# Second tile's first scores read the first tile's key buffer; the copy of its last keys given up; orders searched anew

## The chip, the cores and the metric

The kernel runs on all 8 cores of one Trainium2 chip. Every core computes one of the 8 sequences of the batch by the same program, with no traffic between cores. The metric is the device time in microseconds of the slowest core, taken as the median of several runs. The engines of a core are called by the profile's names: PE (matrix products), DVE and ACT (both can read the accumulation banks psA, psB, psC and psT that PE writes), POOL (can't read them), and SP, which only issues transfers. PEld is the loading of the stationary operand into PE.

## The reference

For each sequence of 256 tokens of width 128, all in fp32:

```python
x = _layernorm(x + _L0_attn_ref(x, ...))            # full attention, 16 heads of 64
y = x
for i in range(6):                                  # _L0_ffn_ref
    y = attn_layer(shift_tokens(y), Wqkv[i], q_scale[i], k_scale[i], Wo[i]) + y
    y = ffn_layer(shift_tokens(y), ln_g[i], ln_b[i], W1[i], b1[i], W2[i], b2[i]) + y
x = _layernorm(x + y)

# attn_layer: q, k are normalised per head, scaled, turned by rotary tables; windows of 32 tokens
bk2, bv2 = (look(bk), look(bv))                     # keys and values of the window before and of the own
sim = jnp.einsum('bhwie,bhwje->bhwij', bq, bk2) * QK_SCALE
sim = jnp.where(mask, -jnp.finfo(sim.dtype).max, sim)
attn = jax.nn.softmax(sim, -1)
out = jnp.einsum('bhwij,bhwje->bhwie', attn, bv2)
```

So the 32 queries of each window see 64 keys: 32 of the window before and 32 of their own.

## The kernel before

**Stages.** A first part (some 45 us) computes the full attention and the first norm. Then come six equal layers, numbered 0 to 5, and a last norm. In the layers the 256 tokens are two tiles of 128 (t = 0 and 1), each tile has four windows of 32, and the 16 heads are worked in two halves (h = 0 and 1) of four pairs. Tile 1 runs a fraction of a layer behind tile 0, so that most of the time both tiles are in work, and the beginning of a layer for tile 0 runs beside the end of the layer before for tile 1.

**One layer of one tile.** PE projects q, k (`project_qk`, L746, order q0, k0, q1, k1) and v (`project_v`, L752, two halves). ACT squares each projection (`square`, L980), DVE makes the rotary products (`rotate`, L1199 and L1201) and sums the squares (L1207), POOL adds the two products (`add`, L569), works out the norm (L575 to L589, with three small ACT operations, L1016 to L1020) and scales (`scale_qk`, L595). PE turns the result (`turn`, L758) into psT, and ACT stores it (`store_qk`: q by L989, k by L996 and L997). PE writes the mask into the score bank (`mask`, L771) and adds the scores (`score`, L782). DVE takes maxima and shifts (L1211, L1217), ACT takes the exponential (L1003), DVE sums (L1223), PE turns the weights P (L758), ACT stores them (L1009), PE weighs the values (`weigh`, L802), DVE divides (L1235), PE turns the context C, ACT stores it, PE multiplies by Wo (`project_out`, L820). DVE adds the residual (`residual`, L1241). Then the norm: PE centres (`deviations`, L722), ACT squares (L952) and makes a first guess of the deviation (L954, L956), DVE refines it (L1158, L1162, L1165) and normalises (L1172), PE turns (L726), DVE applies the gain (L1246). PE multiplies by W1 (`up`, L829, gates and factors), ACT applies GELU (L1027), DVE multiplies (L1253), PE multiplies by W2 (`down`, L838), and DVE makes the next input (`next_x`, L1263), for which the next layer's first projection of that tile waits.

**Keys.** `kT[t]` holds the turned keys of tile t for 8 pairs of heads. Each pair has two planes: head a's keys lie in rows 64a to 64a+63 of plane a, the rest stays zero. Tile 0 has 128 columns a plane; tile 1 has 160, in which the first 32 are a copy of tile 0's last 32 keys. ACT makes that copy in `store_qk` when it stores tile 0's k: for each of the two heads of a pair, L996 (64 rows by 4 pairs by 32 columns) and then L997 (64 rows by 4 pairs by 128 columns). With the copy, every window's score product takes one `[2, 64]` slice of its own tile's buffer as moving operand:

```python
key = WINDOW * max(i - 1 + t, 0)
mm = nc.tensor.matmul(looks(bank[WINDOW * i:WINDOW * i + WINDOW, 128 * c:128 * c + 128]), qT[t][...],
                      kT[t][:, HALF_PAIRS * h + c, :, key:key + LOOK], start=False, ...)
```

A score call issues 16 products (4 pairs c by 4 windows i). The stationary operand is 32 queries wide, so the four windows of one pair use four different 32-column groups of the array and write four different groups of 32 rows of the bank.

**Values.** ACT stores v into `V[t]` (`store_v`, L973), and SP lays it out by windows with small transfers (`lay_out_v`, 6 for tile 0, 8 for tile 1; `cross_v`, 2). `weigh` of half 0 waits for all of them.

**Order.** Every engine runs a written-out order. `over_beats` goes through beats; a layer is 8000 beats, tile 1 has 2292 beats (LAG) added, and tables of beats such as `PROJECT_QK[stage][tile][j]` say at which beat an engine issues a step. Only the order of the beats on one engine counts, the steps themselves wait on semaphores. Stage 0 is layer 0, stage 1 layers 1 to 4, stage 2 layer 5. Within a beat the calls go in the order of the `beat` function.

Of the kernel before, what the change touches and what calls it, by code (L numbers as in the profile page):

```python
# [21 lines left out]
PARTS = 128  # L22
# [3 lines left out]
PAIRS = HEADS // 2  # L26
# [4 lines left out]
WINDOW = 32  # L31
# [43 lines left out]
PROJECT_V = (  # L75
    ((-133, -80), (-2372, -1631)),
    ((901, 1414), (709, 1417)),
    ((1210, 2032), (-185, 35)))
TURN_QK = (
# [3 lines left out]
MASK = (  # L83
    ((-79, 579), (-962, 2254)),
    ((2583, 2952), (1505, 4032)),
    ((2100, 3505), (1411, 1618)))
SCORE = (
    ((125, 1330), (-156, 3099)),
    ((3334, 3734), (2984, 4041)),
    ((2276, 3639), (1619, 2710)))  # L90
SHIFT = (
    ((-1448, -223), (2594, 3551)),
    ((2739, 5357), (4225, 5503)),
    ((3973, 6369), (4151, 4215)))
TURN_P = (
    ((597, 1935), (2035, 3336)),
    ((3744, 3828), (4024, 4344)),
    ((2714, 4033), (2712, 4091)))
PV = (
    ((1333, 2133), (3256, 5614)),  # L100
    ((3825, 4015), (4141, 5411)),
    ((2912, 4578), (3962, 7154)))
TURN_C = (
    ((2128, 2137), (3667, 6119)),
    ((4010, 5949), (4457, 6153)),
    ((4459, 6399), (4224, 7168)))
WO_AT = (
    ((2192, 2497), (6227, 6238)),
    ((6170, 6304), (6224, 6234)),
    ((5777, 9454), (7169, 7170)))  # L110
CENTRE = (
    (4482, 6293),
    (6430, 6478),
    (9464, 7177))
TURN_XN = (
    (5581, 6918),
    (6463, 6974),
    (9479, 7700))
UP = (
    ((5661, 5684), (7840, 7852)),  # L120
    ((6663, 6676), (7631, 7635)),
    ((9993, 10009), (7738, 9737)))
DOWN = (
    (6013, 8227),
    (6821, 7730),
    (12709, 11342))
SQUARE = (
# [3 lines left out]
STORE_V = (  # L131
    ((924, 2730), (612, 2447)),
    ((956, 2689), (946, 1565)),
    ((1682, 2139), (482, 500)))
STORE_QK = (
# [3 lines left out]
EXP = (  # L139
    ((4175, 5092), (3106, 3728)),  # L140
    ((3857, 4097), (3121, 3771)),
    ((2786, 3719), (1686, 1937)))
STORE_P = (
    ((4724, 5120), (3705, 3887)),
    ((3858, 5377), (3509, 4149)),
    ((2793, 3898), (1935, 1948)))
STORE_C = (
    ((5150, 5375), (4015, 5299)),
    ((5388, 5399), (4461, 4578)),
    ((3991, 4443), (2541, 2898)))  # L150
SQUARE_DEV = (
    (5931, 6644),
    (5829, 6521),
    (5203, 10162))
GELU = (
    (6167, 8160),
    (6263, 7659),
    (13755, 11466))
ROTATE = (
# [3 lines left out]
SUM_SQUARES = (  # L163
# [3 lines left out]
MAX = (  # L167
    ((-1558, -1342), (-177, 3393)),
    ((2735, 5303), (4219, 5496)),
    ((3871, 6366), (4151, 4211)))  # L170
SUM_WEIGHTS = (
# [1182 lines left out]
```

## Time and profile before

| what | value |
|---|---|
| median of 3 runs (lowest, highest) | 290.14 us (288.7, 290.24) |
| profiled execution: its time, and the span of its slowest core (core 6) | 292.47 us, 290.6 us |
| spans of the eight cores | 285.7 to 290.6 us |
| mean granted TensorE clock, core 6 | 0.998 |
| busy share of core 6: PE, PEld, DVE, ACT, POOL | 92%, 65%, 75%, 75%, 52% |
| one of layers 1 to 4, from first projection to first projection, core 6 | 38.9 us |

All times below are from core 6 of that execution, counted from its span's start. A row of a timeline gives start, duration (from the start of the first to the end of the last of a merged group), engine, line, operation, output and input by name, the count, and in brackets the idle time before it and what ended it. A PE row's duration holds the way through the array, so the next group can start before it ends: the pace of PE is read from start to start.

### The profile page before, as it was taken

The page shows a single profiled execution, that of the slowest core. Times are in us where ns is not written, and L with a number is a line of the kernel's source. Part 1 is how long each engine was busy: PE and PEld are TensorE (multiplying, and loading weights), DVE is VectorE, ACT ScalarE, POOL GpSimd, SP SyncE. Part 2 cuts the span into 40 slices and gives each one's busy share as a digit, 9 for nine tenths or more (in the row PEclk, how much of TensorE's full clock was granted, in tenths as well). Part 3 has the DMA queues.
Part 4 walks back from the last instruction along what each step waited for, and adds up shares of the span by engine and source line. Part 5 has one row for each costly group of instructions (what it writes and reads, how often), then busy time and mean ns, then how long its engine had stood idle before and what let it go on. Part 6 is the DMA issues. An engine that isn't in the chain of part 4 may idle for free.

```text
span 290.6 us, 7499 instructions; the slowest of 8 cores (285.7 to 290.6 us)
## 1 busy us (share of the span) xinstructions
PE 268.0 (92%) x2775; PEld 188.9 (65%) x2792; DVE 219.2 (75%) x484; ACT 217.0 (75%) x528; POOL 149.9 (52%) x213
## 2 busy tenths in 40 slices
PE   7999998989899998999998999989999999989983
PEld 5575673358675577755686565867557776557983
DVE  0168836987679996699977789877999669886655
ACT  2298946896669986779877699866999668897464
POOL 9400074998027992068950479801699206895020
PEclk9999999999999999999999999999999999999999
DMA  6899900225200756003863007650058100184000
GB/s 131 241 303 287 307 21 0 65 62 145 96 2 10 195 143 239 11 2 86 222 181 134 2 18 224 182 199 0 2 130 231 36 0 2 45 233 128 3 0 18
DMA packets 18036, 31.52 MB, mean 108 GB/s; under 512 B 2896, under 2 KB 4688, under 8 KB 18000
## 3 DMA queue, kind: packets, MB, share of 16 engines
q1 hardware_dynamic: 17856, 31.01, 37.6%
q8 instruction: 22, 0.36, 0.6%
q14 instruction: 14, 0.11, 0.1%
q10 hardware_dynamic: 144, 0.04, 0.1%
HBM read 19.89 MB, written 0.13 MB: 69 GB/s over the span
## 4 chain that ended last, share of the span: by engine, by line
PE 59%; ACT 14%; DVE 10%; POOL 9%; issue 5%; DMA 2%; SPq 0%; DVEq 0%; ACTq 0%; POOLq 0%
PE psT L758 8%; PE psC L820 5%; PE psA L746 5%; POOL arena L569 5%; PE psB L802 4%; PE psB L782 4%; PE psC L758 4%; PE psA L782 3%; PE psC L662 3%; PE psB L746 3%; PE psC L752 3%; ACT L889 2%; DMA arena<-qkw_dram 2%; ACT arena L980 2%; POOL arena L595 2%
## 5 line engine op out<-in xcount | busy, mean ns | idle before, releaser
L569 POOL TENSOR_TENSOR arena<-arena 128x512 f32<-128x512 f32 x48 | 61.2, 1275 | 74.2 <-DVE arena L1201 74.1
L595 POOL TENSOR_TENSOR arena<-arena,rn 128x512 f32<-128x512 f32 x48 | 50.0, 1045 | 2.4
L758 PE MATMUL psT<-ident,arena 128*128 128x128 f32 x288 | 42.4, 276 | 2.2 <-POOL arena L595 2.0
L758 PEld LDWEIGHTS psT<-ident,arena 128*128 128x128 f32 x288 | 32.2, 141 | 15.8 <-POOL arena L595 6.3
L889 ACT ACT_TABLE_LOAD x25 | 32.1, 1283 | 1.6 <-PEq L1345 1.2
L1207 DVE TENSOR_REDUCE n<-arena 128x8 f32<-128x512 f32 x48 | 31.6, 677 | 0.6 <-ACT arena L980 0.5
L997 ACT COPY kT<-psT 64x512 f32<-64x512 f32 x48 | 27.8, 580 | 1.9 <-PE psT L758 1.7
L746 PE MATMUL psA<-wqkv,XS 128*128 128x512 f32 x48 | 25.6, 618 | 1.9 <-DVE XS L1263 1.5
L746 PE MATMUL psB<-wqkv,XS 128*128 128x512 f32 x48 | 25.1, 608 | 0.6 <-DVE arena L1201 0.6
L820 PEld LDWEIGHTS psC<-arena,rest 128*128 128x128 f32 x192 | 23.2, 192 | 2.6 <-issue 2.6
L752 PE MATMUL psC<-wqkv,XS 128*128 128x512 f32 x48 | 24.5, 593 | 0.1
L820 PE MATMUL psC<-arena,rest 128*128 128x128 f32 x192 | 24.4, 276 | 0.0
L1199 DVE TENSOR_TENSOR arena<-psA,tables 128x512 f32<-128x512 f32 x24 | 16.5, 686 | 9.4 <-ACT arena L980 9.4
L565 POOL TENSOR_TENSOR tables<-rotary,scales 128x512 f32<-128x512 f32 x6 | 7.4, 1277 | 27.2 <-DVE Vs L1092 27.2
L1223 DVE TENSOR_REDUCE sums<-arena 128x8 f32<-128x512 f32 x24 | 16.3, 679 | 5.0 <-ACT arena L1003 4.9
L989 ACT COPY arena<-psT 128x512 f32<-128x512 f32 x24 | 14.0, 584 | 5.7 <-PE psT L758 5.6
L980 ACT ACTIVATE arena<-psA 128x512 f32<-128x512 f32 x24 | 14.2, 594 | 5.2 <-PE psA L746 5.2
L1009 ACT COPY arena<-psC 128x512 f32<-128x512 f32 x24 | 14.0, 585 | 5.2 <-PE psC L758 4.7
L1003 ACT ACTIVATE arena<-arena 128x512 f32<-128x512 f32 x24 | 15.2, 634 | 3.1 <-DVE arena L1217 2.9
L1199 DVE TENSOR_TENSOR arena<-psB,tables 128x512 f32<-128x512 f32 x24 | 16.5, 686 | 0.3
L980 ACT ACTIVATE arena<-psB 128x512 f32<-128x512 f32 x24 | 14.4, 599 | 2.9 <-PE psB L746 2.8
L1009 ACT COPY arena<-psT 128x512 f32<-128x512 f32 x24 | 14.0, 588 | 3.2 <-PE psT L758 3.0
(125 smaller groups left out, 603.2 us busy)
## 6 DMA issues: line engine op xcount, KB each, us to landing
wqkv<-wqkv_dram SPq DMA_DIRECT2D x36, 256.0 KB, 4.4
Vw<-arena SPq DMA_DIRECT2D x72, 128.0 KB, 2.4
rest<-rest_dram SPq DMA_DIRECT2D x12, 256.0 KB, 3.8
rest<-rest_dram SPq DMA_DIRECT2D x6, 341.0 KB, 5.6
Vw<-arena SPq DMA_DIRECT2D x24, 64.0 KB, 2.0
rest<-rest_dram SPq DMA_DIRECT2D x6, 192.0 KB, 3.7
scales<-scales_dram SPq DMA_DIRECT2D x1, 768.0 KB, 13.9
arena<-vw_dram SPq DMA_DIRECT2D x2, 256.0 KB, 8.5
```

Of the source, the lines that this page charges most:

```text
L569: nc.gpsimd.tensor_tensor(qs[t][j], qs[t][j], qc[t][j % 2], ALU.add).then_inc(added[t], 1)
L595: nc.gpsimd.tensor_tensor(heads(qs[t][j]), heads(qs[t][j]), rn[t][:, HALF_HEADS * j:HALF_HEADS * j + HALF_HEADS].unsqueeze(2) .to_broadcas ...
L746: nc.tensor.matmul(psAB[t][j % 2][:, :], XS[:, l, tokens(t)], wqkv[:, l % 2, at:at + HALF], start=True, stop=True).then_inc(proj_done[t], 1)
L752: nc.tensor.matmul(psC[t][:, :], XS[:, l, tokens(t)], wqkv[:, l % 2, at:at + HALF], start=True, stop=True).then_inc(projv_done[t], 1)
L758: mm = nc.tensor.transpose(bank[:, 128 * c:128 * c + 128], source[:, 128 * c:128 * c + 128], ident[:, :])
L820: mm = nc.tensor.matmul(psC[t][:, 0:128], rest[:, l % 2, WO + DIM * c:WO + DIM * c + DIM], cT[t][:, c, :], start=c == 0, stop=c == PAIRS - 1)
L889: nc.scalar.preload_act_table_set(name)
L980: nc.scalar.activation(squares[t][j % 2], psAB[t][j % 2][:, :], ACT.Square).then_inc(squared[t], 1)
L997: last = nc.scalar.copy(kT[t][rows, chunks, a, front[t]:front[t] + PARTS], source[rows])
L1009: nc.scalar.copy(dst, bank[:, :].rearrange("p (c t) -> p c t", t=PARTS)).then_inc(stored, 1)
L1199: nc.vector.tensor_tensor(heads(qc[t][j % 2]), heads(bank[:, :]), cos.unsqueeze(1).to_broadcast([PARTS, HALF_HEADS, HEAD]), ALU.mult).then ...
L1207: nc.vector.tensor_reduce(n2[t][:, HALF_HEADS * j:HALF_HEADS * j + HALF_HEADS], heads(squares[t][j % 2]), AX.X, ALU.add).then_inc(summed[t ...
```

## The change

`kT[1]` loses its first 32 columns; both key buffers are now 128 columns a plane. Tile 0's `store_qk` no longer makes the copy (L996), and tile 1's score product of window 0 is issued as two products with the same queries: one reads tile 0's last 32 keys, the other tile 1's first 32, each over both planes. All other windows read as before. The semaphores and waits are the same: `score` of tile 1 already waited for both tiles' keys, and tile 0's `store_qk` already waited for tile 1's scores of the layer before. The memset of `kT[1]` is shorter. All order tables are new, and some steps of the first part change places (one value projection before one q/k projection; three stores on ACT; DVE's small steps, with the making of the bf16 constants earlier). The core of the diff, with the order tables that the prediction speaks of:

```diff
 PROJECT_QK = (
-    ((-4459, -197, -116, -113), (-2406, -2386, -2267, -2179)),
-    ((337, 514, 555, 903), (300, 302, 711, 1416)),
-    ((-49, 491, 595, 1222), (-208, -193, -184, 26)))
+    ((-4690, -1696, -725, 548), (-3033, -2916, -1275, -1012)),
+    ((205, 654, 1126, 1288), (495, 501, 670, 693)),
+    ((329, 389, 808, 1426), (-648, -647, -235, 47)))
 PROJECT_V = (
...
-    ((901, 1414), (709, 1417)),
+    ((754, 2653), (615, 873)),
...
 MASK = (
...
-    ((2583, 2952), (1505, 4032)),
+    ((2720, 2859), (1294, 4063)),
...
 TURN_P = (
...
-    ((3744, 3828), (4024, 4344)),
+    ((3338, 3743), (4063, 4179)),
...
 WO_AT = (
...
-    ((6170, 6304), (6224, 6234)),
+    ((6348, 6356), (6414, 6416)),
...
 UP = (
...
-    ((9993, 10009), (7738, 9737)))
+    ((9632, 9716), (7421, 7427)))
 SQUARE = (
...
-    ((-1213, 28, 944, 1571), (781, 864, 954, 1486)),
+    ((149, 180, 934, 1249), (368, 373, 425, 460)),
...
 STORE_V = (
...
-    ((956, 2689), (946, 1565)),
+    ((1029, 2671), (407, 832)),
...
 MAX = (
...
-    ((2735, 5303), (4219, 5496)),
+    ((4164, 4384), (4184, 5007)),
...
 SUM_WEIGHTS = (
...
-    ((5357, 6302), (5420, 5887)),
+    ((4385, 4731), (4997, 5231)),
...
 RESID = (
...
-    (7760, 6408),
+    (7280, 6222),
...
-        front = (0, WINDOW)
-        kT = [sb(f"kT{t}", [PARTS, PAIRS, 2, front[t] + PARTS]) for t in range(TILES)]
+        kT = [sb(f"kT{t}", [PARTS, PAIRS, 2, PARTS]) for t in range(TILES)]
...
                     for i in range(BLOCKS):
-                        key = WINDOW * max(i - 1 + t, 0)
-                        mm = nc.tensor.matmul(looks(bank[WINDOW * i:WINDOW * i + WINDOW, 128 * c:128 * c + 128]), qT[t][:, HALF_PAIRS * h + c, WINDOW * i:WINDOW * i + WINDOW],
-                                              kT[t][:, HALF_PAIRS * h + c, :, key:key + LOOK], start=False, stop=c == HALF_PAIRS - 1, skip_group_check=True)
+                        scores = looks(bank[WINDOW * i:WINDOW * i + WINDOW, 128 * c:128 * c + 128])
+                        query = qT[t][:, HALF_PAIRS * h + c, WINDOW * i:WINDOW * i + WINDOW]
+                        keys = [kT[k][:, HALF_PAIRS * h + c, :, :] for k in range(TILES)]
+                        if t == 1 and i == 0:
+                            pieces = ((slice(0, WINDOW), keys[0][:, :, PARTS - WINDOW:PARTS]), (slice(WINDOW, LOOK), keys[1][:, :, 0:WINDOW]))
+                        else:
+                            key = WINDOW * max(i - 1, 0)
+                            pieces = ((slice(0, LOOK), keys[t][:, :, key:key + LOOK]),)
+                        for at, moving in pieces:
+                            mm = nc.tensor.matmul(scores[:, :, at], query, moving, start=False, stop=c == HALF_PAIRS - 1, skip_group_check=True)
                 mm.then_inc(scored[t], 1)
...
                 for a in range(2):
                     rows = slice(64 * a, 64 * a + 64)
-                    if t == 0:
-                        nc.scalar.copy(kT[1][rows, chunks, a, 0:WINDOW], source[rows, :, PARTS - WINDOW:PARTS])
-                    last = nc.scalar.copy(kT[t][rows, chunks, a, front[t]:front[t] + PARTS], source[rows])
+                    last = nc.scalar.copy(kT[t][rows, chunks, a, :], source[rows])
                 last.then_inc(stored, 1)
```

CENTRE for stage 1, tile 1 is 6478 in both.

## Rows read from the trace of the kernel before

**Rows 1.** Busy time by stretch: length; busy PE, PEld, DVE, ACT, POOL; clock, DMA share, GB/s.

```profile
48.77:72.19 23.42, 20.88 (x235) 13.18 (x238) 20.23 (x34) 18.28 (x44) 21.58 (x32) 1.00 0.32 80
133.00:171.90 38.90, 36.77 (x420) 26.23 (x423) 32.61 (x69) 31.27 (x72) 21.81 (x33) 1.00 0.42 117
```

**Rows 2.** Groups by line and form: shapes, count, busy us, mean ns, idle before.

```profile
L997 ACT COPY kT<-psT 64x512 f32<-64x512 f32 x48 | 27.8, 580 | 1.9 <-PE psT L758 1.7
...
L782 PE MATMUL psB<-kT,arena 128*32 128x128 f32 x384 | 13.0, 276 | 1.3 <-ACT kT L997 0.7
...
L996 ACT COPY kT<-psT 64x128 f32<-64x128 f32 x24 | 6.2, 257 | 1.9 <-PE psT L758 1.7
```

**Rows 3.** PE's timeline, 137.70 cut at 137.75, cut at 137.86, and uncut.

```profile
137.72 0.32 PE L782 MATMUL psA<-kT,arena 128*32 128x128 f32 x4
...
137.72 0.41 PE L782 MATMUL psA<-kT,arena 128*32 128x128 f32 x5
...
137.72 1.08 PE L782 MATMUL psA<-kT,arena 128*32 128x128 f32 x32
```

**Rows 4.** ACT's timeline: tile 0's second key store.

```profile
139.42 0.26 ACT L996 COPY kT<-psT 64x128 f32<-64x128 f32 x1 [0.23 <-PE psT L758]
...
140.34 0.58 ACT L997 COPY kT<-psT 64x512 f32<-64x512 f32 x1
```

**Rows 5.** PE's timeline: what precedes scores, in a middle layer and in the last.

```profile
140.09 1.02 PE L752 MATMUL psC<-wqkv,XS 128*128 128x512 f32 x2
141.04 1.08 PE L782 MATMUL psB<-kT,arena 128*32 128x128 f32 x32
...
261.90 1.08 PE L782 MATMUL psB<-kT,arena 128*32 128x128 f32 x32 [0.36 <-ACT kT L997]
```

**Rows 6.** Waits of engines: engine line, releaser, total us, times, longest.

```profile
PEld psB L782 <- ACT kT L997: 6.1, 11, 0.8
```

**Rows 7.** PE's timeline: tile 0's projections around tile 1's centring.

```profile
125.12 1.02 PE L746 MATMUL psA<-wqkv,XS 128*128 128x512 f32 x2
125.98 0.47 PE L722 MATMUL psC<-centre,XR 128*128 128x128 f32 x2
126.29 1.02 PE L752 MATMUL psC<-wqkv,XS 128*128 128x512 f32 x2
```

**Rows 8.** ACT's timeline in the same stretch.

```profile
127.33 0.58 ACT L980 ACTIVATE arena<-psA 128x512 f32<-128x512 f32 x1
```

**Rows 9.** DVE's timeline: end of tile 1's scores, tile 0's norm.

```profile
150.22 0.69 DVE L1223 TENSOR_REDUCE sums<-arena 128x8 f32<-128x512 f32 x1 [0.77 <-ACT arena L1003]
...
151.25 0.59 DVE L1241 TENSOR_TENSOR XR<-psC,XS 64x128 f32<-64x128 f32 x2
152.94 0.69 DVE L1211 TENSOR_REDUCE nm<-psB 128x8 f32<-128x512 f32 x1 [1.10 <-PE psB L782]
...
153.80 0.68 DVE L1217 TENSOR_TENSOR arena<-psB,nm 128x512 f32<-128x512 f32 x1
154.40 0.26 DVE L1162 TENSOR_SCALAR rdev<-rdev,spread 128x1 f32<-128x1 f32 x1
```

**Rows 10.** PE's timeline in the same stretch.

```profile
151.05 0.60 PE L758 MATMUL psC<-ident,arena 128*128 128x128 f32 x4
151.79 1.08 PE L782 MATMUL psB<-kT,arena 128*32 128x128 f32 x32
...
155.36 0.33 PE L726 MATMUL psC<-ident,xn 128*128 128x128 f32 x1 [1.05 <-DVE xn L1172]
```

**Rows 11.** Tile 0's values: ACT, SP's issues, PE's first use.

```profile
135.02 0.60 ACT L980 ACTIVATE arena<-psB 128x512 f32<-128x512 f32 x1 [0.26 <-PE psB L746]
...
134.46 3.73 SPq L525 DMA_DIRECT2D Vw<-arena  x6
...
143.45 1.08 PE L802 MATMUL psA<-Vw,arena 128*32 128x128 f32 x32 [0.24 <-ACT arena L1009]
```

**Rows 12.** Transfers by name: count, KB each, median us from issue to landing.

```profile
Vw<-arena SPq DMA_DIRECT2D x72, 128.0 KB, 2.4
```

More of the change, by code:

```diff
@@ L99 @@
+    ((3338, 3743), (4063, 4179)),
+    ((2376, 3513), (3350, 4454)))
 PV = (
[L100 to L102 removed]
+    ((2038, 2164), (3380, 5523)),
+    ((3736, 4016), (4174, 4801)),
+    ((3428, 4864), (4438, 7255)))
 TURN_C = (
[L104 to L106 removed]
+    ((2147, 2192), (4381, 6163)),
+    ((3751, 6343), (4697, 6046)),
+    ((3597, 6964), (5586, 7256)))
@@ L107 @@
 WO_AT = (
-    ((2192, 2497), (6227, 6238)),
-    ((6170, 6304), (6224, 6234)),
-    ((5777, 9454), (7169, 7170)))
+    ((2725, 4591), (6385, 6439)),
+    ((6348, 6356), (6414, 6416)),
+    ((6121, 9548), (7257, 7260)))
 CENTRE = (
-    (4482, 6293),
-    (6430, 6478),
-    (9464, 7177))
+    (5002, 6705),
+    (6460, 6478),
+    (9578, 7293))
 TURN_XN = (
-    (5581, 6918),
-    (6463, 6974),
-    (9479, 7700))
+    (5619, 7028),
+    (6469, 7014),
+    (9598, 7310))
 UP = (
-    ((5661, 5684), (7840, 7852)),
@@ L149 @@
-    ((5388, 5399), (4461, 4578)),
-    ((3991, 4443), (2541, 2898)))
+    ((5499, 5659), (5797, 5882)),
+    ((3502, 5047), (5220, 5860)),
+    ((3642, 5666), (3662, 3678)))
 SQUARE_DEV = (
-    (5931, 6644),
-    (5829, 6521),
-    (5203, 10162))
+    (6671, 6361),
+    (7015, 6391),
+    (6050, 4699))
 GELU = (
-    (6167, 8160),
-    (6263, 7659),
-    (13755, 11466))
+    (7531, 7196),
+    (7469, 7229),
+    (11387, 9120))
 ROTATE = (
[3 rows of a table removed]
[3 rows of a table added]
 SUM_SQUARES = (
[3 rows of a table removed]
[3 rows of a table added]
 MAX = (
-    ((-1558, -1342), (-177, 3393)),
@@ L179 @@
+    ((4387, 5116), (5134, 5243)),
+    ((4450, 6686), (4423, 4453)))
 NORM_CTX = (
-    ((-223, 132), (3675, 5253)),
-    ((5364, 6328), (5982, 6134)),
-    ((6405, 6509), (4399, 4413)))
+    ((3810, 3828), (5004, 5424)),
+    ((4390, 6396), (5246, 5525)),
+    ((4458, 6690), (4438, 4453)))
 RESID = (
-    (5061, 6372),
-    (7760, 6408),
-    (6725, 4496))
+    (4095, 6283),
+    (7280, 6222),
+    (6890, 4705))
 NORMAL = (
-    (5929, 6768),
-    (8061, 6805),
-    (8195, 6610))
+    (5617, 6515),
@@ L191 @@
+    (7425, 7039),
+    (8058, 6855))
 GAIN = (
-    (5939, 7007),
-    (8084, 6986),
-    (9230, 7160))
+    (7158, 7142),
+    (7467, 7423),
+    (9293, 7003))
 HIDDEN = (
-    (5981, 7693),
-    (8329, 7361),
-    (9454, 7163))
+    (7622, 7525),
+    (7542, 7438),
+    (9544, 7258))
 OUT = (
-    (5987, 7740),
-    (8347, 7767),
-    (9460, 11567))
+    (7678, 7921),
+    (7811, 8050),
+    (9555, 7713))
 ADD = (
[3 rows of a table removed]
[3 rows of a table added]
 SCALE_QK = (
[3 rows of a table removed]
-LAST_CENTRE = (6004, 6929)
-LAST_SQUARE_DEV = (6116, 3856)
-LAST_NORMAL = (8374, 12139)
[3 rows of a table added]
@@ L214 @@
+LAST_CENTRE = (7466, 7546)
+LAST_SQUARE_DEV = (3922, 1631)
+LAST_NORMAL = (9344, 15002)
 LAST_TILES = (1, 0)
 GUARD = (
-    ((-6591, -2479), (40, 4166)),
-    ((3609, 5240), (3724, 4487)),
-    ((-369, 1316), (5832, 8780)))
+    ((-6099, -4572), (-2383, 5813)),
+    ((3499, 4671), (4595, 7639)),
+    ((3473, 4879), (4654, 5604)))
 GUESS_NORM = (
-    ((579, 2786), (1780, 2406)),
-    ((48, 2782), (970, 1815)),
-    ((813, 1983), (458, 497)))
+    ((1989, 2128), (739, 2922)),
+    ((509, 1818), (437, 1147)),
+    ((621, 1560), (-275, 239)))
@@ L240 @@
+    ((7403, 7423, 7425), (7027, 7036, 7037)),
+    ((7014, 7153, 7368), (5641, 6852, 6855)))
+LAST_DEV_STEPS = ((5624, 7699, 9209), (6581, 7142, 15001))
 LAY_OUT_V = (
-    (11392, 10221),
-    (5028, 2966),
-    (-2373, 2858))
+    (11168, 9108),
+    (3413, 1997),
+    (-3017, 2529))
 CROSS_V = (
-    9164,
-    2735,
-    -4978)
-LOAD_REST = (-2542, 4641, 5011, 5214)
-LOAD_WQKV = (10285, 10555, 10637, 10738, 10940, 10958)
+    9093,
+    1996,
+    -5345)
+LOAD_REST = (-4596, -4594, -3121, -3089)
@@ L251, in constants @@
+LOAD_WQKV = (9096, 9105, 9113, 9116, 10492, 10545)
 def constants():
```

113 lines of the change are left out of this document (54 added, 59 removed), and 46 rows, old and new, of tables (ADD, NORM_STEPS, ROTATE, SCALE_QK).

## The prediction

> **What bounds the kernel now.** I read the table of the page first: PE is busy for 92% of the span on core 6, no other engine for more than 75%. An average hides stages, so I cut the span. In a middle layer PE is busy for 36.77 of 38.90 us, DVE 32.61, ACT 31.27, POOL 21.81; in layer 0, between POOL's first addition and its last scaling of q and k, it is POOL that is packed, 21.58 of 23.42 us, and PE has room [rows 1]. So four layers go by PE, and the last by PE and chains. In those, time is won only by taking work from PE or by closing one of PE's few holes. Then the chain of waits and the timelines: which hole is where, and who ends it. The largest hole of a middle layer is 1.05 us, ahead of the turning of tile 0's normalised x, and DVE ends it [rows 10]. The other stretch that PE doesn't set lies after tile 1's centring, where ACT has a queue of steps to get through that begins at 127.33 [rows 8].
>
> **What the copy costs.** One copy of last keys is 257 ns as an instruction, against 580 for the main copy, 24 of them, 6.2 us of ACT in all [rows 2]. Back to back they cost less: the store that begins at 139.42 ends its second pair with an instruction that begins at 140.34 [rows 4]. That start is 0.92 us in; without the two copies it would be one main copy in, 0.58 us. So the store is 0.34 us shorter (2 times 0.17), twice a layer, 12 times in the run: 4.1 us of ACT.
>
> Do they lie on the path? The wait table looks promising: PE's weight loading waits 6.1 us in 11 places for that store [rows 6]. But PEld loads ahead while PE still works. In the middle layer the projection that stands before the scores begins at 140.09, the scores at 141.04, 0.95 us later [rows 5]; the same two records of 512 columns take 0.86 us before a centring (125.12 to 125.98) [rows 7]. The keys were stored by 140.34 + 0.58 = 140.92 [rows 4], when the projection was hardly through. So at most 0.09 us there is a wait, and I take 0: the engine has to change from whole-array to 32-column products at this point anyway. In the last layer PE itself stands idle for 0.36 us until the keys are stored [rows 5]; there the shorter store pays. I take 0.3 us for the last layer and 0.3 for layer 0. The bounds are 0 and the full 12 times 0.34 = 4.1 us. What hides the copies in the middle layers is PE's own queue; if that cover goes, they are worth 0.68 us a layer.
>
> **What the second product costs.** Each tile 1 score gets 20 products for 16, two records each: 40 records for 32, 12 such calls, 96 records more with as many weight loads, which on PEld lie beside the products. No row shows a product of 64 columns in a 32-column group, so I bound it. 32 records span 1.08 us, and one lasts 276 ns on average [rows 2, 3], so the last begins about 0.80 us after the first. But they don't follow evenly: four have begun by 137.75, 30 ns after the first, and only five by 137.86 [rows 3]. So they go in rounds of four, one for each column group, and eight rounds with seven steps take 0.80 us: 0.11 us a round of 128 columns. The split group gets the same number of columns, in rounds half as long (0.055 us) and twice as many.
>
> - Low bound: the groups stay independent, and it costs 0. Less than nothing is excluded: no column is saved.
> - High bound: the half rounds are not overlapped by the other groups, 4 pairs times 2 records times 0.055 = 0.44 us a call.
> - Between: every record costs the mean pitch, 0.80/31 = 0.026 us, 8 of them 0.21 us.
>
> I take 0.1 us: the rounds show independent groups, but the other three windows are issued behind both pieces and start and end a half round later or two. The trace has a word against the plain counting of instructions: four records in 30 ns [rows 3] is less than 10 ns apart. The Trainium skill, "TensorE: Matmul & The Clock Gate", Back-to-back issue gap, says that matmuls of up to 64 columns don't follow each other faster than some 25 ns. By that rule a call would grow by 8 times 25 ns, 0.2 us. The trace agrees with it only as a mean over the call, and contradicts it between column groups.
>
> **What the new orders do.** I sorted the beats of both tables on each engine. In the middle layers PE's order differs in three places, ACT's, DVE's and POOL's in a few more. Three matter.
>
> 1. Tile 0's q1 projection now follows the centring of tile 1 (before 555, centring 6478 + 2292 - 8000 = 770, v0 901; now v0 754, centring 770, q1 1126). ACT squares q1 at 127.33, right behind its norm operations, and a store, a table load, the k1 square and GELU queue behind it, then DVE's product and tile 1's next input [rows 8]. q1 would now take v0's place, 126.29 [rows 7]. A projection is squared about 1.1 us after its start, so at 127.4: about 0.05 us later. Bounds: 0 and 0.3.
>
> 2. In DVE's order tile 0's residual now stands ahead of tile 1's sum of weights (before 7712 and 7760, now 7289 and 7280). The residual waits for the last Wo product, and that moves too, behind the mask and the four turns of P (6356 behind 6355, 6355). Those turns and the mask take the 0.74 us from 151.05 to 151.79, in which some 0.09 are the change to 32-column products [rows 10]; so the Wo product and the residual come 0.65 us later, the latter at 151.9 for 151.25 [rows 9]. The sum, which ran in DVE's pause at 150.22, then comes after it, 0.59 + 0.60 us: DVE is free for the second maximum at about 153.1, not 152.94 [rows 9]. Behind the maximum are the shift, then the norm's second step at 154.40 [rows 9], then the turn at 155.36 for which PE already waits [rows 10]. So 0.15 us longer. A score1 that is 0.1 us longer hides in this, the larger counts. Bounds: 0.1 and 0.3.
>
> 3. The store of tile 0's v1 goes behind the squares of tile 1's q0 and k0 (now 2671 behind 2660, 2665). It can begin when the latter, from 135.02, is through, and ends near 136.1; SP's six issues took 3.73 us, and a transfer lands 2.4 us after its issue [rows 11, 12]. The last issue would be at 136.1 + 5/6 of 3.73 = 139.2, landed at 141.6. The first `weigh` is at 143.45 [rows 11]. I cost this at nothing, with 1.8 us of cover. If it goes, `weigh` of tile 0 is late, and PE's whole queue with it. SP's queue has nothing else behind it that is due sooner: cross_v and tile 1's layout, whose values come later.
>
> Moving the turn of q0 ahead of `up` and projv1 behind `down` fills the same holes with other work: 0. In layer 0 POOL's 32 steps are the same in number and POOL is packed: 0 beside the shorter stores. In the last layer both tiles' gates now go ahead of both factors (9632, 7421 + 2292 = 9713, then 9716, 9719), so that GELU of tile 1 doesn't wait: about 0.15 us less. In the first part PE and its DMA waits set the pace and nothing there is shortened: 0, with 0.3 us either way. The shorter memset is over long before the first layer.
>
> **The sum.** A middle layer: first score 0.1, second score with the longer DVE queue 0.15, projection 0.05: 0.30 us. Four of them 1.2 us. The projection once more at the start of layer 5: 0.05. Layer 0: two scores 0.2 less stores 0.3: -0.1. Last layer: 0.2 less 0.3 less 0.15: -0.25. Together +0.9 us on the profiled execution's span of 290.6 us and time of 292.47 us. That execution's time lay 2.3 us above the median of the runs; I add the same difference to the median: 290.14 + 0.9 = 291.0 us. Its own range, with 0 to 0.15 us a score and 0.3 either way in the first part, is 289.8 to 292.2.
>
> **The rivals.**
>
> - *Every record costs its pitch.* 0.21 us a call: a middle layer 0.21 + 0.21 + 0.05 = 0.47, four 1.9; layers 0 and 5 and the rest +0.1. Time 292.1. For it: the mean pitch. Against: the rounds. This is also what the skill's 25 ns would give.
> - *The pieces break the overlap* (the other side). 12 times 0.44 = 5.3, less 0.6 for stores, less 0.15, plus 0.25 for the projections: +4.8, 294.9. It decides from 0.2 us a call on: 12 times 0.2 = 2.4 less 0.6 is beyond half a per cent with the queue on DVE. For it: the two pieces share a group and its queries. Against: nothing else in the rounds is tied.
> - *The stores come onto the path.* All 12 times 0.34: -4.1, with +1.2 for scores and +0.45 for orders: -2.4, 287.7. For it: 6.1 us of waits [rows 6] and the 0.36 us hole [rows 5]; the new orders may have used ACT's freed time where I see none. Against: the middle layer, where the projection covers the store.
> - *Tile 0's values arrive late.* If SP's issues and landings stretch by 2.3 us beside the weight loads, `weigh` is 0.5 us late in five layers: +2.5 and +0.9, 293.5. Against: 1.8 us of cover.
>
> **Chances and range.** Forecast 0.47 (within half a per cent 0.38, slower 0.07, faster 0.02), pitch 0.13 (slower 0.10), overlap broken 0.08 (slower), stores on the path 0.17 (faster 0.13), values late 0.05 (slower), something unnamed 0.10 (faster 0.05, slower 0.05). Half a per cent, 1.45 us, is about what a measurement of this kernel can tell from no change. Sum: faster 0.20, same 0.45, slower 0.35. The range of 8 in 10 reaches from the stores' case to the late values, 287.6 to 293.8 us, and leaves out the broken overlap.
>
> **What would show it.** In the profile after: L996 gone, 24 instructions and 6.2 us less of ACT; L782 with 864 records for 768; tile 1's first score from start to next start 0.1 us longer than tile 0's (0.2: pitch; 0.4: overlap broken). The second maximum of tile 1 some 0.15 us later against the centring; the hole before L726 at 1.1 to 1.3 us; a middle layer of 39.2 us. A middle layer under 38.9 us would prove me wrong: then the shorter store or an order has closed a hole that I took for filled. Over 39.5 us, the split is dearer than a round, or a `weigh` waits for its values.

## The result, and the profile after

The changed kernel takes 292.19 us (median of 4 runs, 291.79 to 294.11), the kernel before 289.76 in the runs beside it (288.7 to 290.24). The ratio is 1.0083, with a 95% interval of 1.0043 to 1.0122: slower, by 0.4 to 1.2%. The forecast was +0.9 us, 291.0 us, most likely within half a per cent. The measured +2.4 us (1.2 to 3.5) is more; the time lies at the very edge of the forecast's own range (289.8 to 292.2), and in the third of the chance that was given to slower.

The core that ended last says little about so small a loss: in the profile of before two cores had begun their layers 3.5 us late. So I cut every core of every trace at the first q projection of each layer. Of before, all eight cores agree to 0.04 us in every layer. The rows that cut a middle layer of before (core 6), and those that cut core 3 of the changed kernel, from PE's timeline (start, duration, instruction, shapes, count):

```profile
121.08 1.12 PE L746 MATMUL psA<-wqkv,XS 128*128 128x512 f32 x2
...
159.98 0.70 PE L746 MATMUL psA<-wqkv,XS 128*128 128x512 f32 x1
```

```profile
42.56 0.67 PE L745 MATMUL psA<-wqkv,XS 128*128 128x512 f32 x1
...
79.49 0.70 PE L745 MATMUL psA<-wqkv,XS 128*128 128x512 f32 x1
...
119.10 0.70 PE L745 MATMUL psA<-wqkv,XS 128*128 128x512 f32 x1
...
158.29 0.70 PE L745 MATMUL psA<-wqkv,XS 128*128 128x512 f32 x1
```

The last two give a middle layer of 39.19 us. The 39.61 us before them, core 3's layer 1, stand alone: that layer takes 39.2 us on the other seven. Medians over the cores, in us (last part: from layer 5's first projection to the last centring; the sum is the median of the cores' own sums, so it is not quite the sum of the columns):

| kernel | layer 0 | a middle layer | last part | sum |
|---|---|---|---|---|
| before | 36.67 | 38.88 | 47.91 | 240.10 |
| changed | 36.93 | 39.18 | 48.24 | 241.96 |
| difference | +0.26 | +0.30 (four times) | +0.33 | +1.86 |

In layer 0 the cores of the changed kernel differ, 36.83 to 37.11 us; in a middle layer and in the last part nearly all agree. 1.86 us of the 2.43 us between the medians stand in the layers. The rest is not seen in the first part, whose median over the cores is 41.8 us in both profiles; it may be what runs differ by, and the interval (1.2 to 3.5 us) holds both.

The scores and stores by shape (line, engine, tile, shapes, count, busy us, mean ns, idle before) answer to [rows 2]:

```profile
L1001 ACT COPY kT<-psT 64x512 f32<-64x512 f32 x48 | 27.9, 581 | 4.8 <-PE psT L757 4.6
...
L789 PE MATMUL psB<-kT,arena 128*32 128x128 f32 x336 | 13.1, 277 | 1.1 <-ACT kT L1001 1.1
...
L789 PE MATMUL psB<-kT,arena 128*32 128x64 f32 x96 | 6.5, 221 | 0.3 <-ACT kT L1001 0.3
```

The 24 copies of [rows 2] are gone. Of the 384 records of psB 336 are left whole and 96 are of half the columns: 864 for both banks, as forecast. The wait of the weight loads for the keys [rows 6] is smaller, but not gone:

```profile
PEld psB L789 <- ACT kT L1001: 5.5, 7, 1.0
```

PE's timeline, middle layer, around tile 1's scores; it answers to [rows 10]:

```profile
144.98 1.11 PE L789 MATMUL psA<-kT,arena 128*32 128x64 f32 x40
146.03 1.09 PE L757 MATMUL psT<-ident,arena 128*128 128x128 f32 x8
...
148.29 0.38 PE L770 MATMUL psB<-band_h,ident_h 128*128 128x512 bf16 x1
148.50 0.60 PE L757 MATMUL psC<-ident,arena 128*128 128x128 f32 x4
148.94 1.06 PE L826 MATMUL psC<-arena,rest 128*128 128x128 f32 x8
149.93 1.12 PE L789 MATMUL psB<-kT,arena 128*32 128x64 f32 x40
150.98 0.49 PE L721 MATMUL psC<-centre,XR 128*128 128x128 f32 x2
...
153.67 0.33 PE L725 MATMUL psC<-ident,xn 128*128 128x128 f32 x1 [1.20 <-DVE xn L1176]
```

A tile 1 score takes 1.05 us to the next start. In before it is 1.02, from 151.79 [rows 10] to the centring:

```profile
152.81 0.49 PE L722 MATMUL psC<-centre,XR 128*128 128x128 f32 x2
```

The hole ahead of the turn of the normalised x is 1.20 us for the 1.05 of [rows 10], and DVE ends it as before. DVE in that stretch, for [rows 9]:

```profile
150.03 0.60 DVE L1245 TENSOR_TENSOR XR<-psC,XS 64x128 f32<-64x128 f32 x2 [2.46 <-PE psC L826]
150.66 0.69 DVE L1227 TENSOR_REDUCE sums<-arena 128x8 f32<-128x512 f32 x1
151.38 0.69 DVE L1215 TENSOR_REDUCE nm<-psB 128x8 f32<-128x512 f32 x1
```

The residual waits 2.46 us for the last output product, the sum of weights comes behind it, and the second maximum 0.40 us after the centring's start, with no wait of its own: DVE holds it up, not the scores. The last thing to see is at the start of tile 1's work, where I had seen nothing. ACT and then PE:

```profile
133.53 0.58 ACT L979 COPY arena<-psC 128x512 f32<-128x512 f32 x1
133.99 1.18 ACT L1001 COPY kT<-psT 64x512 f32<-64x512 f32 x2
```

```profile
134.34 1.02 PE L745 MATMUL psA<-wqkv,XS 128*128 128x512 f32 x2
135.32 0.63 PE L757 MATMUL psT<-ident,arena 128*128 128x128 f32 x4
```

The value store that moved (L979) now stands right ahead of tile 0's first key store. The turn of the second queries writes the bank psT from which that store reads. The store ends at 135.17, the turn starts at 135.32, 0.98 us after the projection. In before it is 0.86 us (core 6):

```profile
136.33 1.02 PE L746 MATMUL psA<-wqkv,XS 128*128 128x512 f32 x2
137.19 0.60 PE L758 MATMUL psT<-ident,arena 128*128 128x128 f32 x4
```

### The profile page after: what moved, and what is told of

The parts are those of the page before. It is cut to its first block, busy times and chain, and to the rows that moved or that the text cites. A ratio compares the mean times of both kernels' runs of the same rounds, so it can differ in the third digit from the quotient of the medians.

```text
span 289.8 us, 7685 instructions; the slowest of 8 cores (287.7 to 289.8 us)
## 1 busy us (share of the span) xinstructions
PE 268.1 (93%) x2888; PEld 189.3 (65%) x2888; DVE 218.7 (75%) x484; ACT 212.8 (73%) x504; POOL 149.4 (52%) x213
## 4 chain that ended last, share of the span: by engine, by line
PE 69%; ACT 11%; DVE 8%; issue 4%; DMA 3%; POOL 3%; SPq 1%; DVEq 0%; ACTq 0%; POOLq 0%
PE psT L757 9%; PE psC L826 7%; PE psA L745 6%; PE psC L751 5%; PE psB L808 4%; PE psB L745 4%; PE psA L789 3%; PE psT L844 3%; ACT L895 3%; PE psC L757 3%; PE psC L661 3%; PE psA L808 3%; PE psB L789 2%; PE psA L835 2%; DMA arena<-qkw_dram 2%
## 5 line engine op out<-in xcount | busy, mean ns | idle before, releaser
L826 PEld LDWEIGHTS psC<-arena,rest 128*128 128x128 f32 x192 | 23.2, 192 | 2.6 <-issue 2.6
L1203 DVE TENSOR_TENSOR arena<-psA,tables 128x512 f32<-128x512 f32 x24 | 16.4, 684 | 6.5 <-ACT arena L986 6.5
L995 ACT COPY arena<-psT 128x512 f32<-128x512 f32 x24 | 14.0, 585 | 6.1 <-PE psT L757 6.0
L1205 DVE TENSOR_TENSOR arena<-psA,tables 128x512 f32<-128x512 f32 x24 | 16.3, 680 | 0.0
```

Of the source, the lines that this page charges most:

```text
L826: mm = nc.tensor.matmul(psC[t][:, 0:128], rest[:, l % 2, WO + DIM * c:WO + DIM * c + DIM], cT[t][:, c, :], start=c == 0, stop=c == PAIRS - 1)
L1203: nc.vector.tensor_tensor(heads(qc[t][j % 2]), heads(bank[:, :]), cos.unsqueeze(1).to_broadcast([PARTS, HALF_HEADS, HEAD]), ALU.mult).then ...
```

## The experiments

The theory after the result: the split product costs next to nothing, the copy had cost nothing in the old orders, and the new orders lose the time, in places that can be named. The rivals: the products' pitch costs it, or the loss is spread over many moves.

**The split alone (e1), the orders alone (e2), the split with the copy (e3), the split everywhere (e4).** The edits in short, in part in words:

```diff
 # e1: before's orders throughout
-kT[1] with 32 keys in front, copy ahead of the key store, one product
+kT[1] of 128 keys, no copy, two products for tile 1's window 0
 # e2: the reverse, on the new orders
 # e3: before, copy kept
+cuts = (0, WINDOW, LOOK) if t == 1 and i == 0 else (0, LOOK)
 # e4: before, copy kept
+cuts = (0, WINDOW, LOOK)          # every window, both tiles
```

> The split product, the shorter key buffer and the copy given up, on all orders of before. Theory (the new orders cost the time, the split nearly nothing, 0.035 us a tile 1 score call): a middle layer of 38.88 + 2 x 0.035 = 38.95 us, layer 0 at 36.7 or a little less, the last part 48.05 to 48.15, the whole within 0.5 us of before (289.3 to 290.3). Rival one (the products' pitch costs, 0.15 us a call, and the new orders had only hidden part of it): middle layer 39.2 or more, the whole at 291.5 or more. Rival two (the stores were on the path): middle layer under 38.7, the whole under 289.

> All orders of the changed kernel, with the copy of the last keys and the single product of before. Theory (the orders cost it): a middle layer of 39.18 - 2 x 0.035 = 39.1 us, the last part at 48.3 or more, the whole at 291.5 to 292.5. Rival (the split costs it): a middle layer back at 38.9, the whole at 290. If the copy had been worth time in the new orders, a middle layer comes out over 39.25.

> The kernel before with its copy kept, and tile 1's first window computed in two products of half the columns (both read the second tile's buffer). The price of the split by itself. Theory: 0.03 to 0.04 us a tile 1 score call, a middle layer of 38.95 us, the whole 0.3 to 0.5 us over before. Rival (mean pitch): 0.2 us a call, a middle layer of 39.3 us, the whole 2.4 us over before. A middle layer under that of the split alone would mean the copy costs nothing at all, one over it what the copy costs.

> The kernel before with every window of every score call in two products of half the columns (copy kept): 16 more products a call in place of 4, and in all four calls of a layer. If the extra records find room in the rounds of four, a call grows by 0.035 to 4 x 0.035 = 0.14 us, a middle layer to 39.0 to 39.4 us. If each extra product costs an issue of its own (0.2 us for four), a call grows by 0.8 us and a middle layer by up to 3.2 us, to 42 us.

| run | layer 0 | middle | last part | sum | time, ratio to before |
|---|---|---|---|---|---|
| e1 | 36.71 | 38.95 | 47.82 | 240.38 | 290.63 us, 1.0013 (0.9985 to 1.0042) |
| e2 | 37.30 | 39.52 | 48.84 | 244.70 | 293.96 us, 1.0127 (1.0087 to 1.0168) |
| e3 | 36.71 | 38.96 | 48.13 | 240.66 | 290.86 us, 1.0032 (0.9998 to 1.0065) |
| e4 | 36.90 | 39.17 | 48.14 | 242.42 | 292.87 us, one run |

e1 and e3 settle the first two points. With the old orders the split costs 0.07 us a middle layer, 0.035 a call, and the copy costs nothing there: 38.95 without, 38.96 with it. It is not unfelt: with the copy, tile 0's second scores take 1.08 us to the next start for 1.01 without, but these 0.07 us are caught up some 4 us later. Layer 0 is 36.71 us with it and without. Only in the last part is e1 quicker than e3, where the cores of e3 differ: 0.1 us between the lowest (47.80 and 47.93), 0.3 between the medians. e4 doses the split: 32 more records a call. PE's timeline of e4, a tile 0 score and what follows it:

```profile
172.56 1.17 PE L785 MATMUL psA<-kT,arena 128*32 128x64 f32 x64
173.66 0.66 PE L758 MATMUL psT<-ident,arena 128*128 128x128 f32 x4
```

1.10 us from start to start for about 1.02 of 32 records: 0.08 us for 32 records more, not the 0.8 of a pitch each.

e2 came out 0.4 us a middle layer above what I expected (39.1), and over the 39.25 us that I had named as the sign of it: in the new orders the copy is dear. The place is one. PE's timeline of e2, same turn as above:

```profile
135.61 0.63 PE L758 MATMUL psT<-ident,arena 128*128 128x128 f32 x4 [0.28 <-ACT kT L997]
```

Against the changed kernel it is 0.33 us late, and what is behind it stays 0.3 to 0.4 us late to the layer's end, though e2 has no split. The new order puts the value store in front: that takes up the 0.34 us by which the key store became shorter, and 0.11 more. In layer 0 the same comparison gives 0.4 us (37.30 for 36.93).

**One engine's old order in the changed kernel (e5 to e8).** Each takes all beats of one engine from before, the rest stays changed; for VectorE, say:

```diff
 RESID = (
-    (4095, 6283),
-    (7280, 6222),
-    (6890, 4705))
+    (5061, 6372),
+    (7760, 6408),
+    (6725, 4496))
 ...
```

> The changed kernel with every order of VectorE of the kernel before (residual behind the sum of weights again, in all layers); all else as changed. Theory (residual ahead of the sum makes the normalisation of the middle layers 0.14 us late): a middle layer at 39.18 - 0.14 = 39.04 us, the whole 0.6 us below the changed kernel, some 291.4 by stages. Rival (the product orders carry the loss): a middle layer unchanged at 39.18 us.

> The changed kernel with every order of TensorE of the kernel before; VectorE, ScalarE, GpSimd and the queues as changed. Theory: in the middle layer only the projection behind tile 1's centring is regained, 0.03 to 0.05 us (39.13 to 39.15 us); in layer 0 the sum behind the turn of the normalised row comes back, 36.93 to 36.8 us. Rival (TensorE's order is where the 0.24 us of a middle layer goes): a middle layer at 38.95 to 39.0 us.

> The changed kernel with every order of ScalarE of the kernel before (table loads and the second value store at their old places). Theory: ScalarE's changes are off the path, a middle layer at 39.15 to 39.2 us and layer 0 at 36.9 us. Rival (the second value store of tile 0 behind tile 1's squares, or the later table load, delays something): a middle layer under 39.1 us.

> The changed kernel with every order of GpSimd and of the loading queue of the kernel before. Theory: scale k0 ahead of add q1 costs the turn of tile 0's second queries 0.07 us, so a middle layer at 39.11 us; the last part gains up to 0.1 us. Rival (no weight in GpSimd's order): 39.18 us unchanged.

| run | layer 0 | layer 1 | layers 2 to 4 | last part | time, ratio to before |
|---|---|---|---|---|---|
| e5 | 38.53 | 39.05 | 39.04 | 48.16 | 293.34 us, 1.0157 (1.0096 to 1.0217) |
| e6 | 39.38 | 40.43 | 39.06 | 49.74 | 298.38 us, 1.0293 (1.0247 to 1.0339) |
| e7 | 41.36 | 41.35 | 39.94 | 50.38 | 304.42 us, 1.0538 (1.0474 to 1.0603) |
| e8 | 38.51 | 39.69 | 39.9 to 40.4 | 49.19 | 300.64 us, 1.0372 (1.0323 to 1.0420) |

As a whole all four missed: layer 0 alone takes 1.6 to 4.4 us more than in the changed kernel, and e5, expected at some 291.4 us, took 293.34. What they tell is in layers 2 to 4. e5 gives back exactly 0.14 us there. But so, at the same turn, does e6, which leaves the residual ahead of the sum and moves the output product back. The loss needs both moves. DVE in e6:

```profile
151.66 0.59 DVE L1245 TENSOR_TENSOR XR<-psC,XS 64x128 f32<-64x128 f32 x2 [1.81 <-PE psC L826]
152.28 0.69 DVE L1227 TENSOR_REDUCE sums<-arena 128x8 f32<-128x512 f32 x1
153.38 0.69 DVE L1215 TENSOR_REDUCE nm<-psB 128x8 f32<-128x512 f32 x1 [0.41 <-PE psB L789]
```

Here residual and sum are done 0.41 us before the second scores, so their order doesn't matter. e6's middle layer is still 0.11 us over the split alone (39.06 to 38.95), with all of PE's old order. The difference appears at one place, the turn of the second queries, which starts 0.96 us after the projection for 0.86 in the split alone. PE in e6:

```profile
136.63 1.02 PE L745 MATMUL psA<-wqkv,XS 128*128 128x512 f32 x2
137.59 0.63 PE L757 MATMUL psT<-ident,arena 128*128 128x128 f32 x4
```

So this delay comes with the order of the other engines, in which ACT has the value store ahead of the key store, and not with PE's.

e7 and e8 missed in the middle layers too: I had expected almost no change, and they are far slower. The orders of the engines are one schedule. In e7 ACT takes the value store at its old place while PE makes the values at the new one, and ACT stands; its timeline in a middle layer:

```profile
177.58 0.58 ACT L979 COPY arena<-psC 128x512 f32<-128x512 f32 x1 [0.60 <-PE psC L751]
```

So swapping one engine's order prices no move of that engine unless its partners move too, and e7 and e8 say nothing of the moves' worth.

**Single moves, one in each middle layer, on the split alone (e9).** In short:

```diff
+# layer 1   WO_AT[t0][1]:  6304 -> 6330
+# layer 2   PROJECT_V[t0][1]: 1414 -> 2030; TURN_QK[t0][0]: 2574 -> 1500; STORE_V[t0][1]: 2689 -> 3200
+# layer 3   WO_AT as layer 1; RESID[t0]: 7760 -> 7700; RECIP[t1][0]: 5443 -> 5780
+# layer 4   RESID, RECIP as layer 3
```

> The split alone on the orders of before (middle layers of 38.95 us), with single moves of the new orders made in one middle layer each. Layer 1: only TensorE's half of a pair, tile 0's second output product behind tile 1's mask and turn. Layer 2: tile 0's second values projection behind the feed-forward products, with its store on ScalarE behind tile 1's first squares and right ahead of the first key store. Layer 3: the output product late and VectorE's residual ahead of tile 1's sum of weights. Layer 4: only VectorE's half, the residual ahead of the sum. Theory: layer 1 38.95, layer 2 39.04 to 39.06 (the key store lands later than the turn of the second queries wants its bank), layer 3 39.09, layer 4 38.95. Rival (the residual's place costs 0.14 us by itself, as was forecast): layer 4 at 39.09 and layer 1 at 38.95. Rival (none of these moves carries the loss): all four at 38.95.

This one run went to a chip whose granted clock stood at 0.81 until layer 2 (its 310.41 us stand beside 308.32 of before on that chip), so layers 1 and 2 give no answer. Layers 3 and 4 were at full clock: 39.23 and 38.95 us. VectorE's half alone (layer 4) costs nothing. The pair costs 0.28 (I expected 0.14): 0.14 of it stand at the turn of the normalised x, as in the changed kernel, and 0.14 ahead of the second scores, where my output product came behind a turn into psC that itself waited. That the value store costs 0.11 was left to the next runs.

**Moves undone in the changed kernel (e10, e11).** In short:

```diff
 # e10
-PROJECT_V middle t0 (754, 2653)     last t1 (-648, 219)
+PROJECT_V middle t0 (754, 1310)     last t1 (-630, 219)
-STORE_V   middle t0 (1029, 2671)
+STORE_V   middle t0 (1029, 1810)
-WO_AT     middle t0 (6348, 6356)    PV layer 0 t1 (3380, 5523)
+WO_AT     middle t0 (6348, 6355)    PV layer 0 t1 (3320, 5523)
 # e11: as e10, with PROJECT_V 1325, and
-TURN_QK   middle t0 (1386, ...)     TURN_P layer 0 t1 (2916, 4164)
+TURN_QK   middle t0 (2300, ...)     TURN_P layer 0 t1 (2700, 4164)
```

> The changed kernel with four moves undone. Middle layers: the second values projection and its store back ahead, the second output product of tile 0 back ahead of tile 1's mask and turn; layer 0: the first weighted sum of tile 1 ahead of the turn of tile 0's normalised row; last layer: the first values projection of tile 1 behind the turn of tile 0's first keys. Theory: the middle layers at 38.95 us (0.24 us back in each), layer 0 at 36.5 to 36.8 us, the last part at 47.9 us, the sum behind the first projection at 240.2 to 240.6 us against 241.96, so the whole at 290.3 to 290.7 us. Rival (the loss is spread over many moves, with no place of its own): the middle layers at 39.1 us or more, and layer 0 and the last part unchanged at 36.93 and 48.24 us.

> The changed kernel with the moves undone that the stretches of the runs so far point to, each with its partner. Middle layers: the second values projection ahead of the feed-forward products together with its store ahead of the guess, the turn of tile 0's first queries behind the feed-forward products (this partner was missing in the run before), the second output product of tile 0 ahead of tile 1's mask and turn. Layer 0: the turn of tile 1's first weights back ahead of the centring, and its weighted sum ahead of the turn of the normalised row. Last layer: the values projection of tile 1 behind the turn of tile 0's first keys, as in the run before. VectorE, GpSimd and the queues stay as changed. Theory: middle layers 38.95 us (layer 1 too), layer 0 36.55 to 36.7 us, the last part 47.98 us, their sum 240.3 to 240.5 against 241.96, so the whole within 0.3 us of the split alone. Rival (VectorE's and GpSimd's new orders hold part of the loss): middle layers at 39.05 or more. Rival for layer 0 (the loss lies in the order of maximum and normalisation on VectorE): layer 0 unchanged at 36.9 us.

e10 ran on that chip too; its cores 4 and 5 were at full clock and are the ones read: layer 0 37.3, layer 1 42.4, layers 2 to 4 39.63, last part 47.98. Three of its nine executions had full clock on every core and took 296.0 to 296.4 us. e11 took 297.11 us, ratio 1.0267 (1.0238 to 1.0296): layer 0 37.1 to 41.3 by core, layer 1 40.7, layers 2 to 4 39.20, last part 47.98. As a repair both failed in layer 0, layer 1 and the middle. In layer 1 of e11 the values projection that I had moved forward waits for ACT's store of the values before it, which stands behind a table load there (core 7):

```profile
88.34 1.12 PE L751 MATMUL psC<-wqkv,XS 128*128 128x512 f32 x2 [1.15 <-ACT arena L979]
```

What they show:

- *The place in the last layer is right.* One move, tile 1's values projection behind the turn of tile 0's keys, gives back 0.26 us in both. PE in the changed kernel:

```profile
249.52 1.02 PE L751 MATMUL psC<-wqkv,XS 128*128 128x512 f32 x2
250.38 1.02 PE L745 MATMUL psB<-wqkv,XS 128*128 128x512 f32 x2
251.24 0.60 PE L757 MATMUL psT<-ident,arena 128*128 128x128 f32 x4
...
253.15 1.08 PE L789 MATMUL psA<-kT,arena 128*32 128x128 f32 x32 [0.30 <-ACT kT L1001]
```

 The keys are turned 0.87 us late, and the first scores wait for their store. In e11 (core 7) the turn comes ahead and the wait is gone:

```profile
251.48 0.60 PE L757 MATMUL psT<-ident,arena 128*128 128x128 f32 x4
251.92 1.02 PE L751 MATMUL psC<-wqkv,XS 128*128 128x512 f32 x2
...
253.87 1.08 PE L789 MATMUL psA<-kT,arena 128*32 128x128 f32 x32
```

- *The place at the value store is right, the repair too narrow.* In e10 the turn of the second queries comes 0.11 us closer to the projection ahead of it, and in e11 a middle layer keeps step with the split alone until tile 0's last keys are turned, 21.5 us in: the 0.11 is gone, and so are the 0.14 at the normalised x. But at that turn 0.20 us are lost and never return: PE's weight load waits 0.29 us for GpSimd's scaling. GpSimd's new order does its third scaling early and its fourth addition late, which fits a guess that comes early; I had put the value store back ahead of that guess, and GpSimd gets it 0.38 us later than in the changed kernel. So the moves on PE, ACT and GpSimd hang together; that this order is what makes GpSimd late is read off its timeline, not tested.
- *Layer 0 was repaired at the wrong place.* Moving the weighted sum forward made it wait. PE in e11, core 7:

```profile
73.59 1.08 PE L808 MATMUL psA<-Vw,arena 128*32 128x128 f32 x32 [1.05 <-DMA Vw<-arena]
```

 Its place alone didn't cost the time: its values weren't there, and its late place in the changed kernel mostly hid that. On two cores of the changed kernel, those with the longest layer 0 (37.09 and 37.11 us), the wait shows. PE on core 2:

```profile
73.09 1.08 PE L808 MATMUL psA<-Vw,arena 128*32 128x128 f32 x32 [0.17 <-DMA Vw<-arena]
```

**Where tile 1's values are late in layer 0.** ACT's store of tile 1's second values, in the split alone (core 4, layer from 41.92) and in the changed kernel (core 3, layer from 42.56):

```profile
60.96 0.59 ACT L979 COPY arena<-psC 128x512 f32<-128x512 f32 x1
```

```profile
65.78 0.59 ACT L979 COPY arena<-psC 128x512 f32<-128x512 f32 x1
```

19.0 us into the layer and 23.2 us. The transfers on SP's queue begin behind it, in the changed kernel:

```profile
66.45 1.76 SPq L524 DMA_DIRECT2D Vw<-arena  x3
68.26 2.03 SPq L526 DMA_DIRECT2D Vw<-arena  x1
70.33 1.83 SPq L524 DMA_DIRECT2D Vw<-arena  x3
72.21 0.58 SPq L526 DMA_DIRECT2D Vw<-arena  x1
```

The last is issued 30.2 us into the layer, and the weighted sum stood at 30.6 in the split alone. In the changed kernel it starts 31.7 to 32.0 us in, behind the turn of the normalised x. Up to tile 1's second scores the changed kernel is still 0.09 us ahead of before; the loss stands behind them.

**The best of each (e12).** The test of that, and the version that the runs point to.

```diff
+SPLIT_LAYERS = (0, LAYERS - 1)      # elsewhere the copy and the single product
 # layer 0: the changed orders up to tile 1's last keys, but on ACT
-store k0 t1, store_v1 t1
+store P0 t0, store_v1 t1            # ahead of the stores of q0, P1 and k0
 # from there, in layers 1 to 5, and on SP: the orders of before
```

> What each run was best in, in one kernel: the orders of before in layers 1 to 5 and for the queue; in layer 0 the changed kernel's orders up to the turn of tile 1's last keys, with one move undone (tile 1's second value store on ScalarE right behind the store of tile 0's first weights, not behind tile 1's first key store), and the orders of before from there; the split product and no copy in layers 0 and 5 alone, the copy and the single product in layers 1 to 4. Theory: layer 0 keeps the 0.24 us that the changed kernel was ahead at tile 0's second scores and no longer gives them back, since the values of tile 1 arrive in time: 36.4 to 36.5 us against 36.67 of before and 36.93 of the changed kernel; layers 1 to 4 38.88, the last part 47.82 us; the sum 239.75 us against 240.10, the whole 0.3 us under before, which the times alone can't tell from no change. Rival (layer 0's loss is not the late value store): layer 0 at 36.7 us or more.

290.94 us for 290.47 of before, ratio 1.0021 (0.9995 to 1.0047): no difference that can be measured. By stretches: layer 0 36.57, a middle layer 38.88, last part 47.82 us, sum 239.94 for 240.10. (These are medians again: on three of its cores the last part takes 48.15, 48.85 and 49.34 us, which I did not follow.) Layer 0, expected at 36.4 to 36.5 us, is 0.36 us quicker than in the changed kernel and 0.10 quicker than before. That is not all of the 0.24 us by which the new orders are ahead at tile 0's second scores: 0.10 are lost again before tile 1's second scores. PE in e12 (core 4, layer from 41.57):

```profile
71.98 1.08 PE L812 MATMUL psA<-Vw,arena 128*32 128x128 f32 x32 [0.31 <-ACT arena L1019]
73.52 0.33 PE L729 MATMUL psC<-ident,xn 128*128 128x128 f32 x1 [0.46 <-DVE xn L1182]
```

The weighted sum starts 30.4 us in and waits for ACT's copy of its weights, no longer for a transfer. e12 differs in the whole tail of layer 0, so it shows that the values in time, together with the old tail, remove the loss; it doesn't price the store alone.

## Why the prediction held as a range and was wrong in its parts

The measured time fell inside the forecast's own range, and the four middle layers came out at the forecast +1.2 us. The whole did not: +0.9 was forecast for the layers, and +1.86 is measured there. The difference is layer 0 and the last part, forecast 0.3 us quicker together and measured 0.59 us slower. And the middle layers' sum was right by luck, as the items show.

- **The stores in the middle layers, 0:** right for the old orders (e1, e3). For the new ones I had it as a rival only; e2 shows that there they are worth 0.33 us a layer, which the new order spends on the value store.
- **The split, 0.1 us a call:** the mechanism was right (rounds by column group), the term too large by three: 0.035 us. The pitch rival (0.21) and the broken overlap (0.44) fall, the latter with e4 too. The rule of the Trainium skill that I weighed ("TensorE: Matmul & The Clock Gate", Back-to-back issue gap) would have made it 0.2 us a call, and e4's 0.8; the runs have 0.035 and 0.08.
- **Step 1, q1's projection behind the centring, 0.05:** nothing. It delays its square by some 0.03 us, and the layer is back in step at the turn of tile 1's normalised x.
- **Step 2, residual and output product, 0.15:** measured 0.14 us, at the turn that was named. The second maximum was to come 0.15 us late against the centring. It comes 0.26 late (0.40 us behind the centring's start for 0.14 before), and 0.12 is caught up behind it. That the longer second score hides in this held: in e2, without the split, the centring comes 0.04 us earlier against what is ahead of it, and the turn of the normalised x does not.
- **Step 3, tile 0's second value store, 0:** this step failed. I followed the store to its transfer and its 1.8 us of cover, which held. I didn't ask what stands behind it on ACT: the first key store, whose bank PE wants next. It costs 0.11 us at the turn, of which 0.09 is left at the layer's end.
- **A middle layer, +0.30, four times:** measured 0.30. Counted from before over the split alone, it is 0.07 for the two scores, 0.09 for the value store and 0.14 for residual and output product. The sum was right because 0.05 too much for the projection, 0.03 for the scores and 0.01 for the residual met the 0.09 for the value store, which I had not seen.
- **Layer 0, -0.1:** +0.26. This step failed. Tile 0's second scores did come 0.24 us earlier, close to the 0.3 that I took for the shorter stores, but not by them alone: with the old orders they bring nothing in layer 0 (36.71 us in e1 and e3), and the new orders with the copy are 0.23 us later than before at these scores (e2). Then the gain is lost again. I read the orders of the middle layers alone closely. In layer 0 tile 1's second value store went behind the key store of tile 1: 4.2 us later, and nothing covered its transfer any more. It is the rival of the late values, in the tile and the layer that I had not looked at.
- **Last layer, -0.25:** +0.33. This step failed. The 0.3 us for the shorter store is 0.1 or little more (e1 against e3) and is lost to the late turn of the keys, 0.26 us (e10, e11). The gates ahead of the factors, -0.15, are worth nothing: from the first product with W1 to the first with W2 it is 2.69 us in the changed kernel (279.73 to 282.42) and in the split alone (277.12 to 279.81).
- **Open:** the 0.11 us of the value store is read off one place in e2, e6, e10 and e11, and no clean run moved it alone. In the last part, 0.16 us between e11 (47.98) and the split alone (47.82) have no place yet. In layer 0 no run prices the late value store by itself. And 0.6 us of the measured 2.43 lie outside the layers.

## What to carry to other kernels

Time taken from an engine that is off the path is a credit: a new order may spend it, and then the old cost is dear again (here 0.33 us a middle layer for a copy that had cost nothing). When a step is moved, ask not only who waits for its result, but what now stands behind it on its own engine and whose bank that holds; and do it for every stage, the first and the last too, since each has an order of its own. Orders of several engines that were found together are one schedule: put moves back with their partners, or the experiment measures the mismatch.

## What the hardware showed that I had not expected

- A product cut in two halves of the columns, for 32-column groups, costs 0.035 us for 8 more records and 0.08 us for 32 more, 2.5 to 4.4 ns a record.
- A hole of PE can cost more than its length. In layer 0 of e11 the weighted sum of core 7 waited 1.05 us and the clock stayed at 1.00. On core 2 it waited 2.06 us, and the stretches behind show (busy us and counts of PE, PEld, DVE, ACT, POOL; granted clock; DMA):

```profile
70.70:72.80 2.10, 0.05 (x4) 0.03 (x1) 1.90 (x5) 0.41 (x2) 0.00 (x0) 1.00 0.35 98
72.80:75.80 3.00, 2.49 (x36) 1.82 (x37) 1.10 (x3) 1.81 (x2) 0.00 (x0) 0.59 0.00 0
75.80:78.80 3.00, 3.00 (x16) 3.00 (x16) 1.40 (x5) 1.44 (x4) 0.00 (x0) 0.50 0.02 5
```

 After the hole the lower of the two levels (1.2 GHz) was granted, and that layer took 41.0 us for core 7's 37.1. Of the eight cores four fell, with waits of 1.88, 1.92, 2.06 and 2.30 us, and four did not, with 1.05, 1.28, 1.33 and 1.89 us; 1.88 and 1.89 stand on different sides, so the length of the wait alone does not decide. In the changed kernel the longest of these waits is 0.21 us (core 5), and the layer's clock is 1.00.
